# A conditioned transformer block on eight cores: order of first loads, ternary steps, hyper products and one rounding copy

**Trace summary.** One profiled execution on the slowest core, in us unless ns is written; L12 is line 12 of the kernel. 1 busy time (PEld: TensorE's weight loads), 2 busy tenths in 40 slices (PEclk: granted clock), 3 DMA queues, 4 the chain that ended last, 5 costly groups with the idle time before them and its releaser, 6 DMA issues.

```text
span 322.9 us, 5413 instructions; the slowest of 8 cores (315.5 to 322.9 us)
## 1 busy us (share of the span) xinstructions
PE 273.8 (85%) x2048; PEld 210.7 (65%) x2048; DVE 196.3 (61%) x404; ACT 173.9 (54%) x359; POOL 91.6 (28%) x102
## 2 busy tenths in 40 slices
PE   1379867572979998699999999999989978999994
PEld 0235433231747686588787789878867866899872
DVE  4543864659486784154789934458984244884485
ACT  2233462481576567546678485666856525644522
POOL 5001000365220259841203270220112314034200
PEclk9999996978799999789999999999999999999999
DMA  7998699998391054021000000200000001000000
GB/s 117 316 313 304 159 173 345 346 352 283 122 331 28 13 139 196 0 71 53 8 1 2 35 0 2 66 18 0 1 12 24 2 32 32 0 3 2 0 32 32
DMA packets 10389, 32.03 MB, mean 99 GB/s; under 512 B 1266, under 2 KB 5171, under 8 KB 7804
## 3 DMA queue, kind: packets, MB, share of 16 engines
q1 hardware_dynamic: 10134, 31.62, 31.5%
q10 hardware_dynamic: 230, 0.08, 0.1%
HBM read 29.58 MB, written 2.11 MB: 98 GB/s over the span
## 4 chain that ended last, share of the span: by engine, by line
PE 63%; DVE 11%; DMA 10%; POOL 6%; ACT 5%; issue 4%; SPq 1%; DVEq 0%; POOLq 0%; ACTq 0%
PE M L444 15%; DMA hload<-in_hyper 6%; PE ST L444 5%; PE TB L433 5%; PE S L433 5%; DMA wqkv_in<-in_wqkv 4%; PE M L579 3%; PE OB L444 3%; PE OB L529 2%; PE S L482 2%; PE OB L433 2%; PE TB L470 2%; PE ST L513 2%; PE ST L433 2%; POOL wup_lo L1786 2%
## 5 line engine op out<-in xcount | busy, mean ns | idle before, releaser
L1821 POOL TENSOR_TENSOR hl<-hf,hh 128x256 fp32r<-128x256 f32 x32 | 24.6, 768 | 80.1 <-ACT hh L1052 79.8
L1402 DVE TENSOR_REDUCE mx<-S 128x4 f32<-128x1024 f32 x32 | 39.0, 1218 | 6.4 <-PE S L482 6.3
L1133 ACT ACTIVATE probs<-ST 128x1024 f32<-128x1024 f32 x32 | 32.9, 1028 | 1.1 <-PE ST L513 0.7
L579 PE MATMUL M<-hload,cond 128*32 128x512 f32 x128 | 19.7, 689 | 10.3 <-DMA hload<-in_hyper 6.7
L444 PE MATMUL M<-bh,wgh_hi 128*128 128x256 f32 x96 | 27.2, 306 | 0.0
L444 PE MATMUL M<-bh,wgh_lo 128*128 128x256 f32 x96 | 24.6, 279 | 0.0
L1040 ACT CAST kq_t<-TB 128x256 fp32r<-128x256 f32 x32 | 11.9, 371 | 23.0 <-PE TB L497 23.0
L1035 ACT CAST kq_t<-TB 128x512 fp32r<-128x512 f32 x32 | 18.8, 587 | 7.9 <-PE TB L470 7.9
L1586 DVE SCALAR_TENSOR_TENSOR gp<-th,M 128x256 f32<-128x256 f32 x24 | 10.1, 419 | 21.1 <-ACT th L1115 21.1
L433 PE MATMUL TB<-wout_hi,hh 128*128 128x256 f32 x56 | 17.5, 312 | 4.8 <-POOL hl L1821 4.8
L444 PEld LDWEIGHTS M<-bh,wgh_hi 128*128 128x128 f32 x96 | 18.0, 188 | 3.9 <-issue 1.2
(11 more groups left out here) (282 smaller groups left out, 777.2 us busy)
## 6 DMA issues: line engine op xcount, KB each, us to landing
hload<-in_hyper SPq DMA_DIRECT2D x16, 1024.0 KB, 11.3
wgh_in<-in_wgh SPq DMA_DIRECT2D x2, 1024.0 KB, 15.6
wup_in<-in_wup SPq DMA_DIRECT2D x2, 1024.0 KB, 7.9
xin<-in_x SPq DMA_DIRECT2D x4, 256.0 KB, 5.6
wdn<-in_wdn SPq DMA_DIRECT2D x1, 1024.0 KB, 18.1
hyp_scratch<-hout SPq DMA_DIRECT2D x32, 32.0 KB
wout_in<-in_wout SPq DMA_DIRECT2D x1, 1024.0 KB, 17.2
frow<-rows_scratch SPq DMA_DIRECT2D x4, 256.0 KB, 3.3
```

Source lines behind the costliest of these rows:

```text
L579: mm = pe.matmul(fill_bank(n)[g * GROUP:(g + 1) * GROUP, :], cond2[:, :], hload[buf][:, g, :], start=True, stop=True)
L1133: A(probs[:, p % P_BUFS, :, :, :].rearrange("p h k q -> p (h k q)"), ST[:, :, :].rearrange("p h n -> p (h n)"), ACT.Exp, scale=SCORE_SCALE ...
L1402: dve.tensor_reduce(mx[:, :, 2 * p:2 * p + 2], S[:, :, :].rearrange("p h (t n) -> p t h n", t=T), AX.X, ALU.max).then_inc(s["max_ready"], 1)
L1821: pool.tensor_tensor(hl[:, f, :], hf[:, f % 2, :], hh[:, f, :], ALU.subtract).then_inc(s["hl_ready"], 1)
```

**Starting point.**

- time, median of 3 runs: 324.15 us (323.36 to 327.58)
- profiled execution: its own time: 324.69 us
- span of its slowest core: 322.9 us (cores 315.5 to 322.9)
- TensorE (PE) busy: 273.8 us, 85%
- VectorE (DVE) busy: 196.3 us, 61%
- ScalarE (ACT) busy: 173.9 us, 54%
- GpSimd (POOL) busy: 91.6 us, 28%
- bytes moved: 32.03 MB, mean 99 GB/s
- chain that ended last: PE 63%, DVE 11%, DMA 10%, POOL 6%, ACT 5%, issue 4%

**Task.**

```python
x = layernorm(x) * weight + bias + tanh(cond @ lin_w.T + lin_b)      # then * weight + bias
x = x + a_alpha * attention(ada_rmsnorm(x))                          # 16 heads of 16
x = x + f_alpha * (silu(h @ gate_w.T) * (h @ hidden_w.T) @ out_w.T + out_b)   # h = ada_rmsnorm(x), 1024 hidden
dWd = ((cond @ Wdd.T + bdd) * 0.1).reshape(B, 128, 256)              # hyper products
dWu = ((cond @ Wdu.T + bdu) * 0.1).reshape(B, 256, 128)
x = x + relu(x @ (Wd + dWd).T + bd) @ (Wu + dWu).T + bu
u = rmsnorm(x) * scale @ up_w.T                                      # val, gate = split(u)
wq = clip(round(down_w / mean(|down_w|)), -1, 1) * mean(|down_w|)    # ternary weight
x = x + act_quant(val * gelu(gate)) @ wq.T
```

**Patch.**

- Loads: `wdn` (down weight, 1 MB) is issued ahead of the first three hyper loads. The store of `rows` and the wait for it, the two halves of `wgh`, `wout`, `deltas` and the first half of `wup` stand at other places among the hyper loads.
- Ternary steps: `down_mean` moves from slot 9 of iteration 0 into `first_input`; `down_quantise`, `down_cut` and `down_trits` move from the end of iteration 0's slots into the projections of iteration -1. `down_sum` writes into `ST` and follows fill 0.
- Hyper products: fill 2 stands ahead of the column products, its copy ahead of the other columns; fill 14 moves from slot 5 to slot 3, and fill 15 uses bank M1.
- Rounding `wgh` to `wgh_hi` moves from ScalarE to VectorE (slots 9, 10 and 11 of iteration 0).
- GpSimd's `hyper_base` moves from slot 8 of iteration 1 to the end of iteration 0; the pieces of `wup` are cut at other slots.

```diff
@@ -209,7 +209,7 @@
 
     EARLY, SLOTS = 3, PAIRS + 4
 
-    FILL_AT = {(0, 4): 5, (0, 6): 6, (0, 8): 7, (0, 9): 8, (0, 11): 9, (1, 5): 14, (1, 6): 15}
+    FILL_AT = {(0, 4): 5, (0, 6): 6, (0, 8): 7, (0, 9): 8, (0, 11): 9, (1, 3): 14, (1, 6): 15}
     FILLS_BEFORE_FFN = 14
 
     TILE_AT = {3: 0, 4: 1, 5: 2, 7: 3, 8: 4, 9: 5, 10: 6, 11: 7}
@@ -226,8 +226,8 @@
 
 
     UP_PIECES = 8
-    UP_AT = {9: (0, 1), 10: (2, 3), 11: (4, 5)}
-    UP_LOW_AT = {9: (0,), 10: (1,), 11: (2, 3)}
+    UP_AT = {8: (0,), 9: (1,), 10: (2, 3), 11: (4, 5)}
+    UP_LOW_AT = {9: (0,), 10: (1,), 11: (2,)}
 
     def up_piece(n):
 
@@ -236,7 +236,7 @@
 
 
     HIDDEN_PIECES = 4
-    HIDDEN_AT = {9: 0, 10: 1, 11: 2}
+    HIDDEN_AT = {9: (0,), 10: (1,), 11: (2, 3)}
 
     def hidden_weight_piece(w, n):
 
@@ -248,7 +248,7 @@
 
     def fill_bank(n):
 
-        return M1 if n == 14 else M0
+        return M1 if n in (14, 15) else M0
 
     def quantised(c):
 
@@ -347,35 +347,30 @@
                 sp.dma_start(small[:, SEQS + D:SMALL], d["small"][:, SEQS + D:SMALL]).then_inc(s["small_loaded"], 16)
                 sp.dma_start(t["ident_bd"][:, :], d["ident_bd"]).then_inc(s["ident_loaded"], 16)
                 whole("wqkv")
+                sp.dma_start(wdn.rearrange("p (k n) -> p k n", k=FT), d["wdn"].rearrange("(k p) n -> p k n", p=P)
+                             ).then_inc(s["wdn_loaded"], 16)
                 for n in range(3):
                     hyper_load(n)
                 whole("wo")
-                sp.dma_start(wdn.rearrange("p (k n) -> p k n", k=FT), d["wdn"].rearrange("(k p) n -> p k n", p=P)
-                             ).then_inc(s["wdn_loaded"], 16)
                 hyper_run(range(3, 5))
             if i == 1:
-                hyper_run(range(14, 16))
+                hyper_run(range(14, 18))
+                sp.wait_ge(s["hyper_done"], FILLS - 1)
+                chunk("wup", 0)
+                hyper_run(range(18, FILLS + len(hload)))
+
+        def setup_rest(i):
+
+            if i == 0:
+                hyper_run(range(7, 9))
+                chunk("wgh", 1)
                 sp.dma_start(deltas[:, :, :], d["deltas"]).then_inc(s["deltas_loaded"], 16)
-                hyper_run(range(16, FILLS + len(hload)))
-
-        def setup_rest(i):
-
-            if i == -1:
-                sp.wait_ge(s["row_steps"], 5)
-                sp.dma_start(d["rows"], rows[:, :, :]).then_inc(s["rows_stored"], 16)
-                hyper_run(range(5, 6))
-            if i == 0:
-                hyper_run(range(6, 7))
-                chunk("wgh", 0)
-                hyper_run(range(7, 8))
-                chunk("wgh", 1)
-                hyper_run(range(8, 10))
+                hyper_run(range(9, 12))
                 whole("wout")
-                hyper_run(range(10, 14))
+                hyper_run(range(12, 14))
             if i == 1:
 
                 hyper_all_stored(sp)
-                chunk("wup", 0)
                 chunk("wup", 1)
                 sp.dma_start(t["bu"][:, :], d["bu"].partition_broadcast(P)).then_inc(s["bu_loaded"], 16)
 
@@ -391,6 +386,13 @@
 
                 after(sp, s["norm_steps"], at(a, 2, 0))
                 sp.dma_start(xin[:, :, :], rows_of(d["x"][a])).then_inc(s["x_loaded"], 16)
+
+                if i == 0:
+                    hyper_run(range(5, 6))
+                    chunk("wgh", 0)
+                    hyper_run(range(6, 7))
+                    sp.wait_ge(s["row_steps"], 5)
+                    sp.dma_start(d["rows"], rows[:, :, :]).then_inc(s["rows_stored"], 16)
 
                 after(sp, s["xf_ready"], at(a, 1, 0))
                 if a >= 1:
@@ -560,7 +562,7 @@
         def down_sum():
 
             pe.wait_ge(s["abs_steps"], 1)
-            pe.matmul(M1[:, 0:1], ones[:, :], wsum[:, :], start=True, stop=True).then_inc(s["sum_ready"], 1)
+            pe.matmul(ST[:, 0, 0:1], ones[:, :], wsum[:, :], start=True, stop=True).then_inc(s["sum_ready"], 1)
 
         def hyper_fill(n):
 
@@ -571,10 +573,8 @@
                 pe.wait_ge(s["scaled_steps"], 5)
             else:
                 pe.wait_ge(s["hyper_copied"], n)
-            if n == 14:
+            if n == 15:
                 pe.wait_ge(s["hf_ready"], 2)
-            if n == 15:
-                pe.wait_ge(s["hf_ready"], 3)
             for g in range(SIDES):
                 mm = pe.matmul(fill_bank(n)[g * GROUP:(g + 1) * GROUP, :], cond2[:, :], hload[buf][:, g, :],
                                start=True, stop=True)
@@ -585,9 +585,9 @@
             if b == 0 and f == 0 and 0 in halves:
 
                 pe.wait_ge(s["hyper_copied"], FILLS_BEFORE_FFN)
-            if b == 0 and f == 3:
-
-                pe.wait_ge(s["hyper_copied"], FILLS)
+            if b == 0 and f in (1, 4):
+
+                pe.wait_ge(s["hyper_copied"], FILLS - (f == 1))
             if b == 0 and f % 2 == 0:
                 pe.wait_ge(s["wgh_lo"], f * HIDDEN_PIECES // FT + 1)
             if f == 0 and 0 in halves:
@@ -787,6 +787,8 @@
                         hidden_tile(b, pairs, tail, 0, (0,))
                     if pairs:
                         pair_in(i, slot)
+                    if (i, slot) in FILL_AT:
+                        hyper_fill(FILL_AT[i, slot])
                     if ffn:
                         hidden_tile(b, pairs, tail, 0, (1,))
                     if pairs:
@@ -817,8 +819,6 @@
                     pair_shift(i, slot - 2)
                 if pairs and slot < PAIRS + 3:
                     key_scores(i, slot - 3)
-                if i == 0 and slot == 10:
-                    down_sum()
                 if tail and pairs and slot == TAIL_AT:
                     quantised_to_features(c, pairs, 1)
                 if pairs and slot >= 7 and slot % 2 and slot < SLOTS - 1:
@@ -843,11 +843,10 @@
                 hidden_down(0, (FT - 1,))
             if front:
                 pe.wait_ge(s["xs_ready"], at(a, 2, 2))
-                if i == 0:
-                    pe.wait_ge(s["abs_steps"], 2)
                 to_features(M1, xs).then_inc(s["xt_full"], 1)
                 if a == 0:
                     hyper_fill(0)
+                    down_sum()
             if ffn:
                 hidden_down(1, range(FT // 2))
             if pairs:
@@ -884,6 +883,7 @@
             if front:
                 qk_project(1)
             if a == 0:
+                hyper_fill(2)
                 column_products(range(2, 5))
             if ffn:
 
@@ -918,7 +918,6 @@
                 v_project(1, (0, 1)).then_inc(s["v_full"], 1)
                 if a == 0:
                     row_products()
-                    hyper_fill(2)
                     pe.wait_ge(s["row_steps"], 4)
                     pe.wait_ge(s["ident_copied"], 2)
                 pair_in(a, 0)
@@ -1005,21 +1004,12 @@
             act.wait_ge(s[name + "_loaded"], 16)
             nc.scalar.copy(t[name][0][:, :, :], loaded[name][:, :, :]).then_inc(s[name + "_hi"], 1)
 
-        def hidden_weight_high(n):
-
-            if n == 0:
-
-                act.wait_ge(s["rows_stored"], 16)
-                act.wait_ge(s["col_steps"], 3)
-                for k in range(K):
-                    act.wait_ge(s[f"wgh{k}_loaded"], 16)
-            nc.scalar.copy(hidden_weight_piece(t["wgh"][0], n), hidden_weight_piece(loaded["wgh"], n)
-                           ).then_inc(s["wgh_hi"], 1)
-
         def up_high(n):
 
             k, cols_ = up_piece(n)
             act.wait_ge(s[f"wup{k}_loaded"], 16)
+            if n == 0:
+                act.wait_ge(s["hyper_done"], FILLS)
             nc.scalar.copy(t["wup"][0][:, k, cols_], loaded["wup"][:, k, cols_]).then_inc(s["wup_hi"], 1)
 
         def square_sums(src, junk, which, ready):
@@ -1151,8 +1141,6 @@
                     act.wait_ge(s["xf_ready"], at(a, 1, 1))
                     after(act, s["xt_full"], at(a, 1, 0))
                     square_sums(xf, xs, 0, s["ss1_ready"])
-                if i == 0 and slot in HIDDEN_AT:
-                    hidden_weight_high(HIDDEN_AT[slot])
                 if i == 1 and slot in UP_AT:
                     for n in UP_AT[slot]:
                         up_high(n)
@@ -1176,8 +1164,6 @@
             if front:
                 act.wait_ge(s["xt_ready"], at(a, 2, 2))
                 nc.scalar.copy(xh[:, :, :], xt[:, :, :]).then_inc(s["xh_ready"], 1)
-                if i == 0:
-                    hidden_weight_high(HIDDEN_PIECES - 1)
                 if i == 1:
                     up_high(6)
                     up_high(7)
@@ -1363,7 +1349,7 @@
         def down_quantise():
 
             dve.wait_ge(s["sum_ready"], 1)
-            dve.tensor_scalar(t["wmean"][:, :], M1[:, 0:1], 1.0 / (HID * D), EPS_Q, ALU.mult, ALU.max
+            dve.tensor_scalar(t["wmean"][:, :], ST[:, 0, 0:1], 1.0 / (HID * D), EPS_Q, ALU.mult, ALU.max
                               ).then_inc(s["abs_steps"], 1)
             dve.wait_ge(s["abs_steps"], 2)
             dve.reciprocal(wrec[:, :], t["wmean"][:, :]).then_inc(s["abs_steps"], 1)
```

(32 more changed lines are left out.)

**Forecast.** TensorE was taken to wait in turn for loads and VectorE at the start, with the chain through GpSimd in the second iteration. Terms 5 - 7 - 5 - 4 = -11 us took 324.15 to about 313 us, range 308 to 319.

**After the run.** Change in run time: -3.5%.

The changed kernel takes 313.97 us (median of 4 runs, 313.85 to 314.18); the kernel before took 325.24 us in 4 runs (323.36 to 327.58). The ratio is 0.9651, 95% interval 0.958 to 0.9722: faster, by 11.3 us. Some executions run in a slower state, with a lower granted clock on one die or both, and are left out of every median here.

What follows compares the result with a forecast made beforehand.

Steps and rivals of the forecast that it cites:

- the term for the load waits: First attention: later start and earlier issue of loads remove most of TensorE's 6.7 us wait for two hyper loads, minus 5.
- the term for setup: Setup: takes 11.4 us of moved ternary steps, VectorE's gaps absorb perhaps 6, so it ends about 5 us later.
- Ternary steps leave their old place: Between first attention and its output: about 9 us vanish, wgh rounding copies expose 2 us, net minus 7.
- Base steps leave GpSimd's busy stretch: Ahead of the hidden tiles' last low parts: GpSimd's 2.36 and 1.61 us steps move into idle time, minus 4.
- The rival: Setup 11 us later, VectorE's ninth slot waits for wgh, gains cut from 16 to 9: about 326 us; no chance given.

**Why the prediction was right, and where its steps missed.**

The total was right: 313 us forecast, range 308 to 319, 313.97 measured. It was right in part by luck: the term for the load waits fell outright, the term for setup was far too large, and these two errors cancelled.

The main cause is where VectorE's and GpSimd's preparation steps ran, in two pieces. First, three of the ternary steps (VectorE's passes over the down weight) stood between the first attention and the next sequence's features while GpSimd computed the low parts of `wgh`, and took 3.05, 3.26 and 2.78 us; in setup, with GpSimd idle, they take 1.28, 1.23 and 1.22. TensorE waited 3.4 us in the median behind them for the attention's output by token, and no longer does. One wait added to the kernel before, which only starts GpSimd's low parts after the last ternary step, made the same steps 1.29, 1.23 and 1.22 us long in their old place and the kernel 319.11 us, where 324.24 us were measured beside it. With the ternary steps alone put back, the changed kernel took 317.57 us instead of 313.97. Second, GpSimd's two base steps (over the adapter's `deltas`) stood ahead of the low parts of the hidden tiles that TensorE awaits; with them alone put back the kernel took 319.00 us, 5.0 more, of which about 3 stand where these steps act (an estimate from the medians over the cores).

- *Ternary steps leave their old place, minus 7 us net of the copies of `wgh` that come in.* The right place. The next features came 5.4 us earlier, at 69.5 us instead of 74.9, and the first hidden tile 7.0 us earlier, at 87.0. The rounding copies now on VectorE brought no clear cost and no clear gain: with them back on ScalarE the kernel took 315.17 us (314.02 to 315.64). The step that was not seen is that 9 us of ternary work was 3.7 us of work, and the rest was GpSimd running alongside.
- *Setup ends 5 us later.* Mis-sized: the first attention's transposes began 1.7 us later (31.9 against 30.2 us), and the ternary steps do not show as the cause. The later three cost 3.7 us in setup, where the forecast carried over their old lengths of about 9. With the steps taken out of setup again, but the down weight still loaded first, the transposes began no earlier (33.2 us), and with the setup of the kernel before left as it was, another run began them at 31.4. What the early load of the down weight brought is a wait of TensorE for the first hyper load, 1.8 us in the median where there was none; it stands in every kernel that loads the down weight first, and in neither of the two that do not.
- *Load waits of the first attention go, minus 5 us.* This step failed. Between 30 and 70 us TensorE's median wait for hyper loads fell only from 5.8 to 4.9 us, and the last hyper product of that attention started at 65.2 us before and 65.1 after. In the profiled core before, the product ahead of it had waited 3.5 us for its load; after, it waited 2.0 us for its own. So that 5 us gain did not come, and setup's later end cost nothing there: the two errors cancelled. The order of the loads mattered elsewhere: with the old order in the changed kernel, the time was 317.53 us, and the first hyper product behind that attention waited 1.5 to 3.0 us for its load in every core, where it waits for none in the changed kernel.
- *Base steps leave GpSimd's busy stretch, minus 4 us.* The mechanism was right as far as it went: TensorE's median wait for the low parts fell from 4.6 to 1.4 us, together with a shift of one `wup` piece, and putting the base steps back alone raised it to 3.15. What the sum left out is the clock: from the first hidden sums to the first gate product the granted clock was 0.84 to 0.92 in the 8 cores before and 1.00 in all after, and that stretch shrank by 2.8 us. Two hyper products at new places took away another 1.2 us of waiting, for VectorE.
- *The rival: setup takes all of it and `wgh` comes late, 326 us.* It did not happen. VectorE did wait 5.3 us for the second half of `wgh` at its ninth slot, but the last hyper product of that attention, behind which TensorE turns the next sequence's rows, started no later than before.

The single runs do not add up: the parts put back cost 3.6 (ternary steps), 5.0 (base steps), 3.6 (load order) and 1.2 us (rounding), 13.4 in all, where the change gave 11.3. The spread of the runs is of that size (316.59 to 319.80 us with the base steps back); that the parts also share waits is likely, and not shown. The hyper products' new places and the shifted `wup` pieces were not put back alone.

**What to carry to other kernels.**

Before moving a slow instruction, look for the same instruction, or one of its shape and types, elsewhere in the trace or against its neighbours: three passes over 2048 elements at about 3 us, beside a reduce over the same 2048 at 2.27, were long because of what another engine did at that time, and one wait was worth nearly half of the whole change. Other cores can hold the sign as well: in three of the eight the first of these passes took 1.29 us in the kernel before. Where a stretch starts at the landing of a load, work ahead of it has room: here the attention began 1.7 us later and its last hyper product no later. A wait of TensorE can cost more than its length: here the stretch behind the shortened waits shrank by another 2.8 us with the granted clock.

**What the runs showed of the hardware.**

VectorE and GpSimd held each other up. Timelines after, of the two engines: GpSimd's four low parts of `wgh`, and a subtraction of VectorE that reads two tiles in SBUF, beside and away from them.

```profile
64.11 9.31 POOL L1776 TENSOR_TENSOR wgh_lo<-wgh_in,wgh_hi 128x1024 fp32r<-128x1024 f32 x4
73.50 1.83 POOL L1789 TENSOR_SCALAR base<-deltas 128x512 f32<-128x512 f32 x1
```

```profile
18.38 0.69 DVE L1655 TENSOR_TENSOR xl<-xt,xh 128x512 fp32r<-128x512 f32 x1 [0.68 <-ACT xh L1166]
...
67.39 0.69 DVE L1377 COPY hout<-M 128x512 f32<-128x512 f32 x1 [3.21 <-PE M L579]
...
72.15 1.82 DVE L1655 TENSOR_TENSOR xl<-xt,xh 128x512 fp32r<-128x512 f32 x1
```

The subtraction took 0.69 us with GpSimd idle and 1.82 us beside the low parts; the copy at 67.39 us, whose one input lies in PSUM, took 0.69 us beside them, as elsewhere. GpSimd paid too: its four low parts took 2.35 or 2.36 us each here, and of the three beside the ternary steps before, the first took 2.38 us and the next two 3.35 and 3.34. There the two engines took turns: the three low parts ended at 70.85, 74.15 and 77.45 us, and the three steps, each begun while one of them ran, 1.1 us behind them, at 71.93, 75.22 and 78.53.

The Trainium skill, "SBUF — State Buffer", section "Who interferes with whom", says that VectorE in its two-port modes, which `tensor_scalar` can enter, and GpSimd lock one pair of SBUF ports for a whole instruction, that whoever issues first keeps it while the other blocks, and that a VectorE instruction with two SBUF inputs contends with GpSimd's reads. The traces agree: 1.23 against 3.26 us for the second ternary step and 0.69 against 1.82 us for the subtraction; and before, in cores 1, 3 and 7, where the first step began 0.4 us ahead of GpSimd's first low part, it took 1.29 us and only the later ones 3.3 and 2.8, while that low part took 3.1 us, as an order of issue would give it.

TensorE's clock is seen at both levels in like matmuls. Before, the granted clock was 0.50 between 134 and 139 us, the lower level (1.2 GHz), and the 256-column products of the first hidden sums took 0.41 us each and started 0.21 us apart; after, at 125 us, it was 1.00, the upper level (2.4 GHz), and they took 0.28 us and started 0.11 us apart. The engine had waited for GpSimd three times, 4.6 us in all and 1.8 us at the longest, ahead of the slow stretch, and 1.4 us in all ahead of the fast one. With GpSimd's base steps alone put back in the changed kernel, the wait was 3.15 us in the median and the granted clock up to the first gate product 0.92 in seven of eight cores, so the clock went with the waits.
